# Scores of the text layers as two 64-row products, and routing of the experts in three parts

## The chip, the cores and the metric

The kernel runs on one core of a Trainium2 chip. The metric is the device time of one execution in microseconds. Three runs of the kernel before gave 704.38, 704.43 and 705.04 us; the median is 704.43 us.

## The reference

Sixteen samples, each an image of 128x128 (64 patches) and a text of 77 tokens, all in float32:

- a patch embedding with two noisy linear layers, and an embedding of the text tokens;
- four text layers: layer norm, attention with 8 heads of 16 dimensions over 77 tokens with a causal mask and a padding mask, layer norm, a gelu network of 512;
- one joint attention over the 141 tokens of each sample with a sparse mask, gated by a linear map;
- a mixture of 16 experts, of which each token takes the three with the highest sigmoid score plus bias, beside a shared expert that all tokens take:

```python
scores = jnp.einsum('bqhd,bkhd->bhqk', q, k) * scale
scores = jnp.where(mask, -jnp.inf, scores)
attn = jax.nn.softmax(scores, axis=-1)
...
x = x + ctx @ Wo[l] + bo[l]
...
_, sel = jax.lax.top_k(affinity + expert_bias, TOP_K)
sel_aff = jnp.take_along_axis(affinity, sel, axis=1)
gating = sel_aff / (sel_aff.sum(axis=-1, keepdims=True) + 1e-09)
```

The expert stage gives, for each token, the shared expert's `down(silu(gate)*up)` plus the same of the three chosen experts, each weighted by its normalised score.

## The kernel before

Tokens lie in 18 tiles of 128 (8 of images, 10 of text). Every engine has its own program, written out in order; they meet at semaphores. There is no planner.

**Text attention.** A layer has 16 units, one for a sample. Keys are transposed, 128 channels on the partitions (8 heads x 16). GpSimd spreads them (`spread_keys`, L574): for every head a copy of the 77 key columns in which only that head's 16 rows are not zero, so 616 columns for 8 heads. One product of the unit's 77 queries with such columns then gives the scores of all heads side by side. `unit_scores` (L415 to 424) does this in two halves of 4 heads, 308 columns each, into two PSUM banks, all 128 rows; the mask is added to each half by a bf16 product with 97 rows (L421). TensorE runs a float32 product as two instructions. `attend_pe` (L478) issues in slot i: the scores of unit i, the eight transposes of unit i-1 (L443), the products with the values of unit i-2 (L460), and the transpose of the context of unit i-3 (L515). VectorE takes the row maxima (L544) and subtracts them (L551), ScalarE takes the exponential (L531) and moves the transposed probabilities out of PSUM (L526). GpSimd may spread the keys of unit b once the scores of unit b-2 are done. Slots 3 and 4 also carry products of the image embedding, slots 11 and 12 those of the output projection, `project`.

**Joint attention.** 24 units. Two of three are as in the text layers with 71 keys (L419). The third is a pair of two samples' 64 image tokens (`pair_scores`, L426): two products with 64 stationary columns each, whose outputs are partitions 0 to 63 and 64 to 127 of one bank (L430), then the masks with 128 columns (L435).

**Routing.** Logits (L1185), a sigmoid on ScalarE (`affinities`, L951), then on VectorE `routing(part, stage)` in 8 stages: bias and `max` (L1579, L1581), `max_index` (L1585), comparisons (L1589), sums, the normalising, and the gates as a high and a low half (L1606, L1607). Part 0 has 13 tiles and is done ahead of the experts; part 1 has 5 tiles, one stage in each of the steps r = 1 to 8. TensorE transposes the gates, one instruction a tile (L1206), ScalarE moves them out (L972).

**Experts.** Six chunks of 3 tiles by 17 steps (16 experts, the shared one last), 102 steps. In step r TensorE does two products `gate` and `up`, each as three float32r instructions (L1214 to L1216), the spreading of the gates over the partitions (`select`, L1241), and the `down` product of step r-2. Between lie `silu` (L980, ScalarE), two multiplications on VectorE (L1621, L1631; the shared expert has one and a memset), and the split into a high half (L989, ScalarE) and a low half (L819, GpSimd). In step 0 TensorE does `gate` and `up`, then waits for the gates, transposes those of 13 tiles, waits for ScalarE, and goes on with `select`. The first 13 steps are written out, then comes a loop over pairs of chunks.

Of the kernel before, what the change touches and what calls it, by code (L numbers as in the profile page):

```python
# [53 lines left out]
E = 16  # L54
# [23 lines left out]
ROUTE_PARTS = [(0, sum(nt for _, nt in OUT_GROUPS[:OUT_EARLY])), (sum(nt for _, nt in OUT_GROUPS[:OUT_EARLY]), TILES)]  # L78
LOGIT_BANKS, GATE_BANKS = (6, 4), (4, 5, 6, 7, 7, 7)
# [33 lines left out]
C_PAIR, C_SIDE = 505, 569  # L113
C_ALL = 571
# [37 lines left out]
HEAD = 13  # L152
# [39 lines left out]
def build(nc, a, out):  # L192
    ctx = ExitStack()
    with ctx:
# [15 lines left out]
        head_mask = const[:, C_HEAD:C_HEAD + NH]  # L210
        eps_t = sb("eps_t", [P, TILES])
# [178 lines left out]
        def kview(slot, nk):  # L390
            return k_exp[:, slot, 0:NH * nk].rearrange("p (h k) -> p h k", h=NH)
# [23 lines left out]
        def unit_scores(i, u):  # L415

            for half in range(2):
# [3 lines left out]
                last = nc.tensor.matmul(dst, u.mask_l[:, 0:u.nq],  # L421
                                        u.mask_r.unsqueeze(1).broadcast_to([u.mask_r.shape[0], 4, u.nk]),
# [55 lines left out]
        def attend_pe(pe, units, group_size, at, kexp_at, spare, project, added, before=lambda i: None,  # L478
                      after=lambda i: None):
            n = len(units)  # L480
            for i in range(n + 3):
                if i < n:
# [4 lines left out]
                    (pair_scores if u.pair else unit_scores)(i, u)  # L487
# [82 lines left out]
        def spread_keys(slot, nk, parts):  # L570

            at, dst = 0, kview(slot, nk)
            for col, n in parts:
                last = nc.gpsimd.tensor_tensor(  # L574
                    dst[:, :, at:at + n], kT[:, col:col + n].unsqueeze(1).broadcast_to([P, NH, n]),
                    head_mask.unsqueeze(2).broadcast_to([P, NH, n]), ALU.mult)
# [116 lines left out]
        def _(pool):  # L693
# [22 lines left out]
            with pool.Fori(0, LAYERS) as l:  # L716
                for b in range(B):
# [7 lines left out]
                    spread_keys(b % 2, S_TXT, [(T0 + b * S_TXT, S_TXT)])  # L725
# [100 lines left out]
        def _(act):  # L826
# [136 lines left out]
            affinities(0)  # L963
            for g in range(OUT_EARLY, NO):
                norm_out(OUT_GROUPS[g], base + NA + g + 2, OUT_BANKS[g])
            affinities(1)
# [3 lines left out]
            def take_gates(g):  # L970
                act.wait_ge(gT_psum, g + 1)
                nc.scalar.activation(gateT[0:2 * E, group_cols(OUT_GROUPS[g])],  # L972
                                     ps[0:2 * E, GATE_BANKS[g], 0:OUT_GROUPS[g][1] * P], ACT.Copy).then_inc(gT_sb, 1)

            def expert_act(c, r):
                if taken(c, r):
# [13 lines left out]
                if isinstance(c, int) and c == 0 and r in (10, 12):  # L990
                    take_gates(OUT_EARLY + (r - 10) // 2)
# [9 lines left out]
        def _(pe):  # L1001
# [195 lines left out]
            logits(0)  # L1197
            for g in (4, 5):
                norm_transpose(pe, OUT_GROUPS[g], base + NG + g + 1, OUT_BANKS[g])
            pe.wait_ge(hT_sb, hbase + NA + NO)  # L1200
            logits(1)
# [535 lines left out]
```

## Time and profile before

| | |
|---|---|
| median of three runs | 704.43 us |
| the profiled execution | 705.76 us, of which the span of the trace is 703.9 us |
| TensorE matmul busy | 643.8 us |
| VectorE, ScalarE, GpSimd busy | 470.0, 323.0, 331.7 us |
| TensorE's granted clock, mean of the span | 0.964 |

The profiled execution is 1.33 us above the median and 1.86 us above its own span. The busy time of TensorE is that of overlapping instructions with modelled ends, so the distance between starts says more than a duration. Granted clock 1.0 is 2.4 GHz and 0.5 is 1.2 GHz.

### The profile page before, as it was taken

How to read it: one execution, taken by the hardware profiler on the slowest of the kernel's cores; microseconds unless marked ns; L12 is line 12 of the kernel's file. 1: busy time of each engine (PE TensorE's matmuls, PEld its weight loads, DVE VectorE, ACT ScalarE, POOL GpSimd, SP SyncE). 2: the span in 40 equal slices, each digit the busy share in tenths (PEclk: the TensorE clock that was granted, in tenths of full speed). 3: DMA queues.
4: the chain of work that ended last, by engine and by line, in shares of the span. 5: the costliest groups of instructions: out<-in, count | busy, mean ns of one | idle time of the engine just before them, and what ended most of it. 6: DMA issues, size and time to landing. Idle time of an engine off the chain costs nothing.

```text
span 703.9 us, 14154 instructions
## 1 busy us (share of the span) xinstructions
PE 643.8 (91%) x4848; PEld 537.0 (76%) x4848; DVE 470.0 (67%) x1218; ACT 323.0 (46%) x586; POOL 331.7 (47%) x358
## 2 busy tenths in 40 slices
PE   0489999999999999999996989998779999999997
PEld 0268877788777887678874458887769999999996
DVE  3856767667666676766768346688876666666664
ACT  2124463344633445435462245664455555555553
POOL 6643325533335333353245065555535555555554
PEclk9979999999999999999999899998589999999999
DMA  8000001000010000100001001110000000000000
GB/s 268 16 13 1 2 5 42 11 0 0 4 41 11 0 0 4 41 0 0 0 0 45 1 0 47 47 46 12 1 0 2 13 2 11 0 11 11 1 13 12
DMA packets 11982, 12.95 MB, mean 18 GB/s; under 512 B 2489, under 2 KB 9993, under 8 KB 11818
## 3 DMA queue, kind: packets, MB, share of 16 engines
q1 hardware_dynamic: 10186, 10.46, 5.1%
q10 hardware_dynamic: 1440, 1.40, 0.6%
q0 software_dynamic: 320, 0.63, 0.3%
q8 instruction: 19, 0.31, 0.2%
q14 instruction: 17, 0.14, 0.1%
HBM read 11.31 MB, written 1.18 MB: 18 GB/s over the span
## 4 chain that ended last, share of the span: by engine, by line
PE 79%; DVE 11%; POOL 5%; issue 3%; ACT 1%; DMA 1%; POOLq 0%; DVEq 0%; SPq 0%; ACTq 0%
PE ps L460 12%; PE ps L419 11%; PE ps L1214 8%; PE ps L1216 7%; PE ps L1215 7%; PE ps L443 7%; PE ps L1110 4%; DVE x_norm L602 3%; PE ps L421 3%; PE ps L1241 2%; PE ps L1079 2%; POOL rstd L611 2%; PE ps L630 2%; POOL x_tok L699 2%; PE ps L1016 1%
## 5 line engine op out<-in xcount | busy, mean ns | idle before, releaser
L574 POOL TENSOR_TENSOR k_exp<-kT,const 128x616 f32<-128x616 f32 (+1 forms) x96 | 99.0, 1040 | 138.7 <-PE ps L421 92.1
L819 POOL TENSOR_TENSOR hg_lo<-qT,hg_hi 128x384 fp32r<-128x384 f32 x102 | 104.1, 1021 | 82.8 <-ACT hg_hi L989 82.8
L419 PE MATMUL ps<-k_exp,qT 128*77 128x308 f32 (+1 forms) x320 | 106.1, 419 | 0.9 <-DVE v_pair L1516 0.9
L544 DVE TENSOR_REDUCE neg_max<-ps 77x8 f32<-77x616 f32 (+2 forms) x88 | 68.3, 776 | 55.2 <-PE ps L421 51.0
L526 ACT ACTIVATE probsT<-ps 77x616 f32<-77x616 f32 (+2 forms) x88 | 59.1, 672 | 98.4 <-PE ps L443 89.7
L1621 DVE TENSOR_TENSOR qT<-qT,ps 128x384 f32<-128x384 f32 x102 | 56.5, 554 | 53.3 <-ACT qT L980 44.9
L980 ACT ACTIVATE qT<-ps 128x384 f32<-128x384 f32 x102 | 50.2, 492 | 84.3 <-PE ps L1216 84.3
L531 ACT ACTIVATE probs<-probs 77x616 f32<-77x616 f32 (+2 forms) x88 | 61.7, 701 | 48.4 <-DVE probs L551 47.9
L460 PE MATMUL ps<-v_txt,probsT 77*77 77x68 f32 (+3 forms) x1024 | 78.3, 229 | 0.3
L460 PEld LDWEIGHTS ps<-v_txt,probsT 77*77 77x77 f32 x1024 | 76.6, 149 | 1.1 <-DVE ctx_sb_t L564 1.1
L551 DVE TENSOR_TENSOR probs<-ps,neg_max 77x616 f32<-77x616 f32 (+2 forms) x88 | 68.4, 777 | 3.0
L1214 PE MATMUL ps<-h_hi,w_lo 128*128 (+1 forms) x204 | 69.7, 341 | 0.0
L1216 PE MATMUL ps<-h_lo,w_hi 128*128 (+1 forms) x204 | 68.8, 337 | 0.0
L1215 PE MATMUL ps<-h_hi,w_hi 128*128 (+1 forms) x204 | 68.8, 337 | 0.0
L443 PEld LDWEIGHTS ps<-const,probs 77*77 77x77 f32 (+1 forms) x640 | 54.4, 147 | 15.4 <-issue 5.7
L1631 DVE TENSOR_TENSOR qT<-qT,ps 128x384 f32<-128x384 f32 x96 | 53.3, 555 | 13.0 <-PE ps L1241 3.6
L602 DVE TENSOR_SCALAR x_norm<-x_tok,mv,rstd 128x128 f32<-128x128 f32 x118 | 46.6, 499 | 21.7 <-POOL rstd L611 21.7
L443 PE MATMUL ps<-const,probs 77*77 77x77 f32 (+1 forms) x640 | 57.5, 233 | 3.4 <-ACT probs L531 2.8
L617 PE MATMUL ps<-const,x_norm 128*128 128x128 f32 x120 | 23.1, 314 | 33.5 <-DVE x_norm L602 32.4
L989 ACT ACTIVATE hg_hi<-qT 128x384 fp32r<-128x384 f32 x102 | 52.7, 516 | 0.8 <-DVE wait_carrier L1625 0.4
L419 PEld LDWEIGHTS ps<-k_exp,qT 128*77 128x77 f32 x320 | 42.8, 155 | 13.4 <-issue 1.7
L609 POOL TENSOR_TENSOR veps<-mv,eps_t 128x3 f32<-128x3 f32 (+2 forms) x36 | 7.3, 204 | 90.3 <-DVE mv L595 90.3
(182 smaller groups left out, 1285.5 us busy)
## 6 DMA issues: line engine op xcount, KB each, us to landing
w_stage<-in_w_exp SPq DMA_DIRECT2D x17, 192.0 KB, 2.4
w_t<-in_w SPq DMA_DIRECT2D x8, 256.0 KB, 2.7
out_tokens<-x_tok SPq DMA_DIRECT2D x6, 192.0 KB, 2.1
patches<-in_patches SPq DMA_DIRECT2D x1, 1024.0 KB, 11.4
w_qkv_t<-in_w_qkv SPq DMA_DIRECT2D x4, 192.0 KB, 2.3
row<-in_row SPq DMA_DIRECT2D x4, 192.0 KB, 3.5
x_norm<-in_pos SPq DMA_DIRECT2D x1, 576.0 KB, 9.4
jrow<-in_jrow ACTq DMA_DIRECT2D x1, 328.0 KB, 7.4
```

Of the source, the lines that this page charges most:

```text
L419: nc.tensor.matmul(dst, qT[:, u.qcol:u.qcol + u.nq], u.kslot[:, 4 * half:4 * half + 4, 0:u.nk], start=True, stop=False, skip_group_check=True)
L443: last = nc.tensor.transpose(ps[0:u.nk, 4 + h // 4, (h % 4) * u.nq:(h % 4 + 1) * u.nq], probs[0:u.nq, j % 2, h // 4, (h % 4) * u.nk:(h % 4 ...
L460: last = nc.tensor.matmul(ps[0:u.nq, 6, lo * VW:(h + 1) * VW], probsT[0:u.nk, j % 2, h // 4, (h % 4) * u.nq:(h % 4 + 1) * u.nq], u.vals[0: ...
L531: nc.scalar.activation(probs[0:u.nq, i % 2, :, 0:4 * u.nk], probs[0:u.nq, i % 2, :, 0:4 * u.nk], ACT.Exp).then_inc(probs_sb, 1)
L544: nc.vector.tensor_reduce(neg_max[0:u.nq, i % 2, :].rearrange("p (a h) -> p a h", a=2), scores_at(i, u).rearrange("p a (h k) -> p a h k", ...
L551: nc.vector.tensor_tensor(probs[0:u.nq, i % 2, :, 0:4 * u.nk].rearrange("p a (h k) -> p a h k", h=4), scores_at(i, u).rearrange("p a (h k) ...
L574: last = nc.gpsimd.tensor_tensor(dst[:, :, at:at + n], kT[:, col:col + n].unsqueeze(1).broadcast_to([P, NH, n]), head_mask.unsqueeze(2).br ...
L602: last = nc.vector.tensor_scalar(x_norm[:, t, :], x_tok[:, t, :], mv[:, t, 0:1], rstd[:, t:t + 1], ALU.subtract, ALU.mult)
L819: nc.gpsimd.tensor_tensor(hg_lo[:, r % 2, :], hg_t[:, r % 2, :], hg_hi[:, r % 2, :].bitcast(F32), ALU.subtract).then_inc(hglo_sb, 1)
L1214: nc.tensor.matmul(dst, w_lo[:, e, w * D:(w + 1) * D], x_hi, start=start, stop=False)
L1215: nc.tensor.matmul(dst, w_hi[:, e, w * D:(w + 1) * D], x_hi, start=False, stop=False)
L1216: return nc.tensor.matmul(dst, w_hi[:, e, w * D:(w + 1) * D], x_lo, start=False, stop=stop)
```

## The change

1. `kview(..., 4)` gives the text units a key tile of 4 x 77 = 308 columns. `spread_keys` gets a mask of 4 columns, `half_mask`: column j is 1 in the rows of head j and of head j+4. Rows 0 to 63 then hold the keys of heads 0 to 3, rows 64 to 127 those of heads 4 to 7, in the same columns. `half_scores` multiplies rows 0 to 63 of queries and keys into one bank, rows 64 to 127 into the other, and then adds both masks. The joint attention stays as it was.
2. Routing has three parts, of 4, 9 and 5 tiles. Only the first is done ahead of the experts. The stages of the second come in steps 1 to 8, of the third in steps 9 to 14. The gates of the first 4 tiles are transposed in step 1, those of the other five groups in steps 9, 11, 13, 15 and 17, all into bank 7.
3. The shared expert is the first of each 17 steps. Step 0 needs no gates. 20 steps are written out ahead of the loop instead of 13.

```diff
@@ constants
-ROUTE_PARTS = [(0, sum(nt for _, nt in OUT_GROUPS[:OUT_EARLY])), (sum(nt for _, nt in OUT_GROUPS[:OUT_EARLY]), TILES)]
-LOGIT_BANKS, GATE_BANKS = (6, 4), (4, 5, 6, 7, 7, 7)
+ROUTE_GROUPS = [(0, 1), (1, OUT_EARLY), (OUT_EARLY, NO)]
+ROUTE_PARTS = [(sum(nt for _, nt in OUT_GROUPS[:a]), sum(nt for _, nt in OUT_GROUPS[:b])) for a, b in ROUTE_GROUPS]
+LOGIT_BANKS, GATE_BANK = (6, 3, 4), 7
+ROUTE_STEPS = {**{r: [(1, r - 1)] for r in range(1, 9)}, 9: [(2, 0)], 10: [(2, 1)], 11: [(2, 2), (2, 3)], 12: [(2, 4)],
+               13: [(2, 5), (2, 6)], 14: [(2, 7)]}
+GATE_STEPS = {9: 1, 11: 2, 13: 3, 15: 4, 17: 5}
-HEAD = 13
+HEAD = 20
@@ text units
+        half_mask = const[:, C_HEAD4:C_HEAD4 + 4]
-            return [Unit(S_TXT, S_TXT, T0 + b * S_TXT, kview(b % 2, S_TXT), v_txt[:, b],
+            return [Unit(S_TXT, S_TXT, T0 + b * S_TXT, kview(b % 2, S_TXT, 4), v_txt[:, b],
+        def half_scores(i, u):
+            for half in range(2):
+                rows = slice(64 * half, 64 * half + 64)
+                nc.tensor.matmul(ps[0:u.nq, 2 * (i % 2) + half, 0:4 * u.nk], qT[rows, u.qcol:u.qcol + u.nq],
+                                 u.kslot[rows, :, 0:u.nk], start=True, stop=False, skip_group_check=True)
+            for half in range(2):
+                last = nc.tensor.matmul(ps[0:u.nq, 2 * (i % 2) + half, 0:4 * u.nk], u.mask_l[:, 0:u.nq],
+                                        u.mask_r.unsqueeze(1).broadcast_to([u.mask_r.shape[0], 4, u.nk]),
+                                        start=False, stop=True, skip_group_check=True)
+            last.then_inc(scores_psum, 1)
-                    spread_keys(b % 2, S_TXT, [(T0 + b * S_TXT, S_TXT)])
+                    spread_keys(b % 2, S_TXT, [(T0 + b * S_TXT, S_TXT)], half_mask)
@@ ScalarE, experts
-                    if r == 0:
-                        for g in range(OUT_EARLY):
-                            take_gates(g)
+                    if isinstance(c, int) and c == 0 and r == 1:
+                        take_gates(0)
-                if isinstance(c, int) and c == 0 and r in (10, 12):
-                    take_gates(OUT_EARLY + (r - 10) // 2)
+                if isinstance(c, int) and c == 0 and r - 1 in GATE_STEPS:
+                    take_gates(GATE_STEPS[r - 1])
@@ TensorE, experts
+                e = (e - 1) % (E + 1)
+                    if first and r == 1:
+                        pe.wait_ge(aff_sb, len(ROUTE_PARTS))
                     split_product(ps[:, 2 + r % 2, 0:CHUNK], 1, e, h_hi[:, tok], h_lo[:, tok]).then_inc(up_psum, 1)
-                    if r == 0:
+                    if first and r == 1:
                         pe.wait_ge(gates_sb, 1)
-                        pe.wait_ge(aff_sb, 2)
-                        for g in range(OUT_EARLY):
-                            transpose_gates(g)
-                        pe.wait_ge(gT_sb, OUT_EARLY)
+                        transpose_gates(0)
+                        pe.wait_ge(gT_sb, 1)
-                if isinstance(c, int) and c == 0 and r in (9, 11):
-                    g = OUT_EARLY + (r - 9) // 2
-                    pe.wait_ge(gates_sb, 2)
+                if first and r in GATE_STEPS:
+                    g = GATE_STEPS[r]
+                    pe.wait_ge(gates_sb, 2 if g < OUT_EARLY else 3)
                     pe.wait_ge(gT_sb, g)
                     transpose_gates(g)
@@ VectorE, experts
-                    shared = r % (E + 1) == E
+                    shared = r % (E + 1) == 0
-                if isinstance(c, int) and c == 0 and 1 <= r <= 8:
-                    routing(1, r - 1)
+                if isinstance(c, int) and c == 0:
+                    for part, stage in ROUTE_STEPS.get(r, ()):
+                        routing(part, stage)
```

## Rows read from the trace of the kernel before

**Rows 1.** The page: busy time of each engine, with its share of the span.

```profile
PE 643.8 (91%) x4848; PEld 537.0 (76%) x4848; DVE 470.0 (67%) x1218; ACT 323.0 (46%) x586; POOL 331.7 (47%) x358
```

**Rows 2.** The page: the chain that ended last, shares by engine.

```profile
PE 79%; DVE 11%; POOL 5%; issue 3%; ACT 1%; DMA 1%; POOLq 0%; DVEq 0%; SPq 0%; ACTq 0%
```

**Rows 3.** Timeline, one text unit: start us, us, engine, line, operation, tiles.

```profile
242.66 0.30 PE L421 MATMUL ps<-txt_mask,mask_l_bf 97*77 97x308 bf16 x1
...
244.42 0.27 PE L515 MATMUL ps<-const,ctx_sb_t 77*128 77x77 f32 x1
...
244.52 0.68 PE L419 MATMUL ps<-k_exp,qT 128*77 128x308 f32 x2
...
244.66 0.72 ACT L531 ACTIVATE probs<-probs 77x616 f32<-77x616 f32 x1 [0.43 <-DVE probs L551]
...
245.04 0.30 PE L421 MATMUL ps<-txt_mask,mask_l_bf 97*77 97x308 bf16 x1
...
245.70 0.30 PE L421 MATMUL ps<-txt_mask,mask_l_bf 97*77 97x308 bf16 x1
...
245.83 0.71 PE L443 MATMUL ps<-const,probs 77*77 77x77 f32 x8
```

**Rows 4.** Chain in order of time, start of a layer's attention: start us, us, what.

```profile
131.83 0.14 issue
...
134.02 0.11 issue
```

**Rows 5.** Timeline, a pair unit of the joint attention.

```profile
449.08 0.28 PE L515 MATMUL ps<-const,ctx_sb_t 77*128 77x77 f32 x1
...
449.30 1.08 PE L430 MATMUL ps<-k_exp,qT 128*64 128x256 f32 x8
...
450.31 0.39 PE L435 MATMUL ps<-pair_mask,ident_bf 128*128 128x256 bf16 x2
...
450.54 0.70 PE L443 MATMUL ps<-const,probs 77*71 77x77 f32 x8
```

**Rows 6.** Chain in order of time, from routing to the first gates.

```profile
505.04 0.29 DVE kT L1579
...
505.36 1.10 DVE top L1581 x13
...
506.49 1.99 DVE place L1585 x14
...
513.92 2.97 PE ps L1206 x13
...
517.45 0.44 PE ps L1241
```

**Rows 7.** Timeline, TensorE in the first two expert steps.

```profile
509.84 0.52 PE L1214 MATMUL ps<-h_hi,w_lo 128*128 128x384 f32 x1
...
510.48 0.52 PE L1216 MATMUL ps<-h_lo,w_hi 128*128 128x384 f32 x1
...
518.95 0.34 PE L1214 MATMUL ps<-h_hi,w_lo 128*128 128x384 f32 x1
```

**Rows 8.** Timeline, VectorE in steps 1 to 3, stages of 5 tiles between.

```profile
520.18 0.37 DVE L1579 TENSOR_TENSOR kT<-kT,jrow 128x80 f32<-128x80 f32 x1
...
521.10 0.55 DVE L1621 TENSOR_TENSOR qT<-qT,ps 128x384 f32<-128x384 f32 x1
...
523.06 0.55 DVE L1621 TENSOR_TENSOR qT<-qT,ps 128x384 f32<-128x384 f32 x1
```

**Rows 9.** Chain in order of time, steps 8 and 9 of the experts.

```profile
531.30 0.17 PE ps L1241
...
533.04 0.17 PE ps L1241
...
533.74 0.22 PE ps L1206 x2
```

**Rows 10.** Windows: stretch, PE, PEld, DVE, ACT, POOL busy (count), granted clock, DMA, GB/s.

```profile
500.00:506.00 6.00, 5.49 (x25) 4.69 (x24) 5.14 (x20) 0.73 (x2) 4.88 (x6) 0.50 0.01 1
```

More of the change, by code:

```diff
@@ L112 @@
 C_IOTA = 489
-C_PAIR, C_SIDE = 505, 569
-C_ALL = 571
+C_PAIR, C_SIDE, C_HEAD4 = 505, 569, 571
+C_ALL = 575
 PAD_ROW = 96
@@ L388, in build, with kview @@
         s_out = sem("s_out")
-        def kview(slot, nk):
-            return k_exp[:, slot, 0:NH * nk].rearrange("p (h k) -> p h k", h=NH)
+        def kview(slot, nk, heads=NH):
+            return k_exp[:, slot, 0:heads * nk].rearrange("p (h k) -> p h k", h=heads)
         def text_units():
-            return [Unit(S_TXT, S_TXT, T0 + b * S_TXT, kview(b % 2, S_TXT), v_txt[:, b],
+            return [Unit(S_TXT, S_TXT, T0 + b * S_TXT, kview(b % 2, S_TXT, 4), v_txt[:, b],
                          mask_l_bf[0:PAD_ROW + 1, :], txt_mask[0:PAD_ROW + 1, b, :],
@@ L486, in attend_pe @@
                         pe.wait_ge(shifted_sb, at(i - 1))
-                    (pair_scores if u.pair else unit_scores)(i, u)
+                    (pair_scores if u.pair else half_scores if u.kslot.shape[1] == 4 else unit_scores)(i, u)
                 before(i)
@@ L568, in attend_dve, with spread_keys @@
                 beside(i)
-        def spread_keys(slot, nk, parts):
-            at, dst = 0, kview(slot, nk)
+        def spread_keys(slot, nk, parts, mask=head_mask):
+            heads = mask.shape[1]
+            at, dst = 0, kview(slot, nk, heads)
             for col, n in parts:
                 last = nc.gpsimd.tensor_tensor(
-                    dst[:, :, at:at + n], kT[:, col:col + n].unsqueeze(1).broadcast_to([P, NH, n]),
-                    head_mask.unsqueeze(2).broadcast_to([P, NH, n]), ALU.mult)
+                    dst[:, :, at:at + n], kT[:, col:col + n].unsqueeze(1).broadcast_to([P, heads, n]),
+                    mask.unsqueeze(2).broadcast_to([P, heads, n]), ALU.mult)
                 at += n
@@ L1205, in transpose_gates @@
                     r = ROUTE_TILES.index(t0 + k)
-                    last = nc.tensor.transpose(ps[0:2 * E, GATE_BANKS[g], k * P:(k + 1) * P],
+                    last = nc.tensor.transpose(ps[0:2 * E, GATE_BANK, k * P:(k + 1) * P],
                                                gates[:, r, :].bitcast(F32), ident)
@@ L1219, in expert_pe @@
                 k, e = divmod(r, E + 1)
+                e = (e - 1) % (E + 1)
+                first = isinstance(c, int) and c == 0
                 if r == ROUND:
-                    pe.wait_ge(gT_sb, NO)
                     pe.wait_ge(hlo_sb, NO)
@@ L1245, in expert_pe @@
                     kj, ej = divmod(j, E + 1)
+                    ej = (ej - 1) % (E + 1)
                     pe.wait_ge(hglo_sb, c * ROUND + (j + 1))
-                    if ej == 0 and kj >= 1:
+                    if ej == E and kj >= 1:
                         pe.wait_ge(final_sb, c * 2 + kj)
+                        if first:
+                            pe.wait_ge(gT_sb, NO)
                     split_product(ps[:, 6 + kj % 2, 0:CHUNK], 2, ej, hg_hi[:, j % 2, :], hg_lo[:, j % 2, :],
-                                  start=(ej == 0), stop=(ej == E)).then_inc(d_psum, 1)
-                if isinstance(c, int) and c == 0 and r in (9, 11):
-                    g = OUT_EARLY + (r - 9) // 2
-                    pe.wait_ge(gates_sb, 2)
+                                  start=(ej == E), stop=(ej == E - 1)).then_inc(d_psum, 1)
+                if first and r in GATE_STEPS:
+                    g = GATE_STEPS[r]
+                    pe.wait_ge(gates_sb, 2 if g < OUT_EARLY else 3)
                     pe.wait_ge(gT_sb, g)
@@ L1617, in expert_dve @@
                     dve.wait_ge(silu_sb, c * ROUND + (r + 1))
-                    shared = r % (E + 1) == E
-                    if shared:
+                    shared = r % (E + 1) == 0
+                    if shared and r >= 2:
                         dve.wait_ge(hglo_sb, c * ROUND + (r - 1))
```

11 lines of the change are left out of this document (7 added, 4 removed).

## The prediction

> **What bounds the kernel now.** I read the busy times first: TensorE 643.8 of 703.9 us, the next engine 470.0 [rows 1]. Then the chain that ended last: TensorE holds 79% of it, VectorE 11% [rows 2]. So time is taken out by fewer or shorter TensorE stretches, and in a few places where TensorE waits. The change touches 64 text units and the head of the experts, so I read one text unit in the timeline. The reader is to see that TensorE's instructions follow each other without a hole: the second mask product starts at 242.66 and again at 245.70, a unit each 3.04 us. Within it the stretch from the context transpose (244.42) to the next unit's head transposes (245.83) is 1.41 us: 0.10 to the first scores, 0.52 for the two instructions of 308 columns (244.52 to 245.04), then the mask, the second half (0.66 with the mask before it, so 0.14 for a mask), and the last mask 0.13 [rows 3]. One float32 instruction over 308 columns thus costs 0.26 us, four of them 1.04 us.
>
> **Part 1a, the two 64-row products.** The number of instructions stays: four over 308 columns. They cost less only if the products in rows 0 to 63 and 64 to 127 run at the same time. No row of before has products that differ in rows; the nearest are the pair units, which differ in output columns. There eight instructions of 256 columns (0.26 x 256/308 = 0.216 us each, 1.73 in a row) take 1.01 us, from 449.30 to 450.31 [rows 5]. That is four times 0.216 = 0.865 and 0.145 more: two by two they run together. I take the same for the 64-row products. The price of going in and out of the divided array is in the same rows: transpose to first product 0.22 us (449.08 to 449.30) against 0.10 in a text unit [rows 3, 5], and the 0.145. The masks afterwards cost 0.23 for two of 256 columns (450.31 to 450.54), what the text unit's 0.13 to 0.14 a piece give for that width; here 0.28. The new stretch is 0.22 + 2 x 0.26 + 0.145 + 0.28 = 1.165 us, against 1.41 to 1.42: 0.25 to 0.26 us less a unit; I take 0.26.
>
> The Trainium skill, "TensorEngine Tiling (Array Packing)", section Tiling Modes, says that changing the tiling mode drains TensorE. It speaks against this change, since each unit changes twice; the trace agrees, with the 0.265 us of rows 5. By its sentence that small contract dimensions give "up to 2x", the whole 0.52 us would be gained, which rows 5 do not give to the pair units.
>
> Bounds: nothing paid for going in and out gives 0.52 us a unit; twice the pair's price gives 0. I stay with the nearest row, the pair.
>
> **Part 1b, what is late next.** From the start of the second mask (242.66) the maxima, the subtraction and the exponential end at 244.66 + 0.72 = 245.38, 2.72 later [rows 3]. Where TensorE waited for an exponential it went on 0.10 to 0.14 after it [rows 4]; say 2.82. The transposes of unit i need this, and stand two slots behind in the order: M(i) being the start of the second mask of unit i, flip(i) >= M(i) + 2.82, and M(i) comes one slot of TensorE's work W, less 0.14, after flip(i-2). So two slots cannot be shorter than W + 2.82 - 0.14. With W = 3.04 - 0.26 = 2.78 that is 2.73 a slot: below 2.78, so TensorE still bounds, by a hair. VectorE's own work in a slot (two passes of 0.80, and the small ones of unit i-2) fits. At a layer's start it does not: TensorE already waits for the first exponential (0.14 at 131.83) and for the second (0.11 at 134.02) [rows 4]. Unit 0's gain goes forward, since the chain starts earlier; those of units 1 and 2 fill a wait. So 14 of 16 units pay: 14 x 0.26 x 4 layers = 14.6 us; I take off 0.1, since in slots 11 and 12 VectorE also adds the projection: **14.5 us**.
>
> **Part 1c, GpSimd.** It writes 308 columns where it wrote 616. It is idle half of the span [rows 1] and off the chain there, so I count nothing; it gives some cover for unit 1's keys, which come later than TensorE now wants them otherwise.
>
> **Part 2, the head of the experts.** Now VectorE starts routing of 13 tiles at 505.04; TensorE has the first step's products done early (last instruction starts 510.48) and waits till 513.92 to transpose 13 gates (2.97 us), then for ScalarE, until `select` at 517.45 [rows 6, 7]. The second step's two products, its `select`, and then step 2 begins at 518.95 [rows 7]. After the change step 0 needs no gates, and the second step follows at once. The clock is at 0.50 there, the 1.2 GHz level, though TensorE was busy 5.49 of 6 us [rows 10]; an instruction is 0.32 (two from 509.84 to 510.48) [rows 7]. Six more: the last ends at 510.48 + 7 x 0.32 = 512.72. Routing 4 tiles instead of 13 ends far earlier: the rows scale with the tiles where they are 13 small instructions (1.10 and 1.99 us) [rows 6]; with 4.5 us in all it ends at 509.5, so nobody waits. Four transposes at 2.97/13 = 0.23 give 513.64; ScalarE's move and its two hand-overs took 517.45 - 516.89 = 0.56 for 3 tiles, with 4 some 0.66: `select` at 514.3, its 0.32, step 2 at 514.6. **Gain 4.35 us** at step 2. Should the clock have risen by then it is 0.6 more; should it stay low through step 2, some 1.4 less.
>
> What is given back in steps 1 to 17. (a) 14 gates are transposed there instead of 5, each 0.11 (two in 0.22) [rows 9]: 9 x 0.11 = 1.0 us. (b) VectorE. A step of TensorE takes 1.74 us (531.30 to 533.04) [rows 9]; VectorE's own two products with their gap make 1.12 (521.10 to 522.2), and a stage of 5 tiles is 0.92 for stage 0 (520.18 to 521.10) and 1.96 - 1.12 = 0.84 for stage 1 (521.10 to 523.06) [rows 8]. So 5 tiles overrun two steps by 0.3 and 0.2. With 9 tiles stage 0 gains 4 x 1.10/13 = 0.34 and stage 1 4 x 1.99/13 = 0.61: overruns 0.6 and 0.8, and the later ones hover about zero. That is 0.9 more, of which I leave 0.6 to TensorE because the two steps between a product and its use give some slack; part 2's stages in steps 9 to 14 again overrun, two of them doubled up, but beside the transposes: 0.3. (c) The gates of part 1 are finished at the end of step 8 and wanted in step 9, those of part 2 in 14 and 15: 0.3 us of waiting. (d) The last expert is now an ordinary one: a product of 0.55 [rows 8] in place of the memset, then the whole chain to the end: 0.5. Sum 4.35 - 1.0 - 0.9 - 0.3 - 0.5 = **1.65 us**. The order of experts and the 20 steps written out cost nothing that I can see: as many instructions, as many turns of the loop.
>
> **Sum.** 14.5 + 1.65 = 16.15 us. The profiled execution took 705.76, so 689.6 for one like it; it stands 1.33 above the median, from which 704.43 - 16.15 = **688.3 us**.
>
> **Rivals.**
> - *Not together.* Row halves run one after the other. For: no row shows them; both halves send their sums down the same output columns to the same partitions, which the pair's products do not. Then the price of dividing is paid for nothing: 0.22 + 1.04 + 0.145 + 0.28 = 1.685 against 1.42, 0.265 us more a unit, 14.8 in all: 704.43 + 14.8 - 1.65 = 717.6 us, slower. It decides as soon as less than half of the 0.52 us overlaps. Against: rows 5.
>   The Trainium skill, "TensorE: Matmul & The Clock Gate", Part 3, has products in different row groups start some 4 ns apart, 3.07 times as fast with four: against this rival; no run here shows it yet.
> - *Dividing by rows is free.* For: part of the pair's price may belong to dividing the columns alone. W = 2.52, and now part 1b's chain bounds: (2.52 + 2.68)/2 = 2.60, 0.44 a unit. (0.52 + 13 x 0.44) x 4 = 25.0 us: 677.8 us.
> - *The chain behind the scores bounds already*, at 2.9 a slot, since the 0.05 us between 2.73 and 2.78 is small beside what ScalarE's and VectorE's extra work in some slots adds, or dividing costs double. Half of 14.5 is left: 695.5 us.
> - *The split of routing brings nothing*: VectorE's overrun takes the 4.35 back. 690.0 us; inside the forecast's own range.
>
> **How the numbers follow.** Forecast 0.60, free division 0.15, chain or dearer division 0.14, not together 0.10, the change without effect 0.01. A change below 0.2% (1.4 us) cannot be told from none. Faster 0.89, same 0.01, slower 0.10. The forecast's own range is 685 to 692; 8 in 10 takes in the free division and the chain: 677 to 697.
>
> **What would show it.** In the timeline of a text unit the 64-row products should start in twos some 10 ns apart, 0.26 us between twos, and units of pure attention should be 2.78 us apart; 3.3 would be the first rival, 2.6 the second. In slots 5 to 10 of a layer TensorE should have no wait for the exponential. In the experts, step 2 should begin 4 to 5 us earlier against step 0, of which 1.5 to 2 should be left by step 20; GpSimd's spreading should take under 0.8 us. The forecast is wrong if the 64-row instructions have starts in a single file.

## The result and the profile after

The changed kernel takes 686.93 us (median of 4, 686.69 to 689.70) beside 704.73 of the kernel before on the same chip. The ratio is 0.9755, interval 0.9728 to 0.9781: 17.3 us less, where 16.15 were forecast. The two profiled executions are 686.72 and 705.76 us, their spans 684.9 and 703.9, so the traces differ by 19.0 us.

The page of the changed kernel: busy times, chain by engine, and the group of GpSimd's spreading (busy us, mean ns of one | idle before):

```profile
PE 627.1 (92%) x4848; PEld 516.8 (75%) x4848; DVE 467.5 (68%) x1231; ACT 322.7 (47%) x587; POOL 297.4 (43%) x358
...
PE 79%; DVE 10%; POOL 5%; issue 4%; ACT 1%; DMA 0%; POOLq 0%; DVEq 0%; SPq 0%
...
L594 POOL TENSOR_TENSOR k_exp<-kT,const 128x308 f32<-128x308 f32 (+1 forms) x96 | 65.7, 693 | 155.3 <-PE ps L440 108.4
```

TensorE is as far ahead of the other engines as in [rows 1, 2], with 16.7 us less to do, and one spreading takes 0.69 us on average. One text unit in the timeline of the changed kernel, to be laid beside [rows 3]:

```profile
235.44 0.26 PE L534 MATMUL ps<-const,ctx_sb_t 77*128 77x77 f32 x1
...
235.63 0.75 PE L437 MATMUL ps<-k_exp,qT 64*77 64x308 f32 x4
...
235.68 0.72 ACT L550 ACTIVATE probs<-probs 77x616 f32<-77x616 f32 x1 [0.43 <-DVE probs L570]
...
236.31 0.47 PE L440 MATMUL ps<-txt_mask,mask_l_bf 97*77 97x308 bf16 x2
...
236.62 0.72 PE L462 MATMUL ps<-const,probs 77*77 77x77 f32 x8
```

From the context transpose to the head transposes it is 235.44 to 236.62, 1.176 us in the trace's nanoseconds; forecast 1.165. The other units of the text layers have 1.165 to 1.182 there, and 1.412 to 1.427 in the kernel before. The four 64-row instructions start in twos: 7 ns between the two of a pair, 0.32 us from pair to pair, and 0.36 to the mask. A unit of plain attention takes 2.79 us (forecast 2.78).

The head of the experts in the changed kernel, beside [rows 6, 7]: the gates of 4 tiles are transposed from 495.75, ScalarE moves them at 496.84, `select` starts at 497.48, and the second step's product follows at 497.76.

```profile
495.75 1.05 PE L1227 MATMUL ps<-const,gates 128*32 128x128 f32 x4
...
496.84 0.59 ACT L993 ACTIVATE gateT<-ps 32x512 fp32r<-32x512 f32 x1 [1.32 <-PE ps L1227]
497.48 0.44 PE L1263 MATMUL ps<-gateT,select 128*128 128x384 f32 x1 [0.68 <-ACT gateT L993]
...
497.76 0.34 PE L1235 MATMUL ps<-h_hi,w_lo 128*128 128x384 f32 x1
```

Where the 19.0 us went, from the moments at which the two traces signal the same semaphore (scores, up products, last product):

| stretch | us less |
|---|---|
| before the first unit's scores | 2.04 |
| first to last scores of the four text layers, 3.23 + 3.25 + 3.26 + 3.25 | 12.99 |
| last scores of a layer to the first of the next | 0.54 + 0.93 + 0.91 |
| last text layer to the joint layer | -0.44 |
| joint attention | 0.0 |
| head of the experts, to step 2 | 4.23 |
| steps 2 to 20 | -1.75 |
| step 20 to the last step | 0.05 |
| last expert | -0.48 |

The -0.44 is clock: the same six products took 5.33 us instead of 4.87 there. TensorE stood at 0.50 for 6.8 us in both traces, but the products met 5.2 us of it instead of 4.3.

The first row is in part chance. Eleven of the traced kernels have the same program as the changed one up to the first unit's scores, and TensorE starts these anywhere from 40.7 to 44.1 us; VectorE's first `x_norm`, which the gathers set, lies anywhere from 18.4 to 21.1.

### The profile page after: what moved, and what is told of

It reads as the page before. It is cut to its first block, busy times and chain, and to the rows that moved or that the text cites. A ratio compares the mean times of both kernels' runs of the same rounds, so it can differ in the third digit from the quotient of the medians.

```text
span 684.9 us, 14170 instructions
## 1 busy us (share of the span) xinstructions
PE 627.1 (92%) x4848; PEld 516.8 (75%) x4848; DVE 467.5 (68%) x1231; ACT 322.7 (47%) x587; POOL 297.4 (43%) x358
## 4 chain that ended last, share of the span: by engine, by line
PE 79%; DVE 10%; POOL 5%; issue 4%; ACT 1%; DMA 0%; POOLq 0%; DVEq 0%; SPq 0%
PE ps L479 13%; PE ps L1235 8%; PE ps L1237 8%; PE ps L1236 8%; PE ps L462 7%; PE ps L437 6%; PE ps L1130 5%; PE ps L440 3%; DVE x_norm L622 3%; PE ps L1263 2%; POOL rstd L631 2%; PE ps L426 2%; PE ps L1099 2%; PE ps L650 2%; POOL x_tok L719 1%
## 5 line engine op out<-in xcount | busy, mean ns | idle before, releaser
L594 POOL TENSOR_TENSOR k_exp<-kT,const 128x308 f32<-128x308 f32 (+1 forms) x96 | 65.7, 693 | 155.3 <-PE ps L440 108.4
L1646 DVE TENSOR_TENSOR qT<-qT,ps 128x384 f32<-128x384 f32 x102 | 56.5, 554 | 52.7 <-ACT qT L1001 44.1
L1656 DVE TENSOR_TENSOR qT<-qT,ps 128x384 f32<-128x384 f32 x96 | 53.2, 555 | 10.8 <-PE ps L1263 1.4
L622 DVE TENSOR_SCALAR x_norm<-x_tok,mv,rstd 128x128 f32<-128x128 f32 x118 | 46.0, 493 | 21.1 <-POOL rstd L631 21.1
L637 PEld LDWEIGHTS ps<-const,x_norm 128*128 128x128 f32 x120 | 15.6, 163 | 43.5 <-issue 22.2
L437 PE MATMUL ps<-k_exp,qT 64*77 64x308 f32 x256 | 47.8, 450 | 0.0
```

Source lines behind the costliest of these rows:

```text
L437: nc.tensor.matmul(ps[0:u.nq, 2 * (i % 2) + half, 0:4 * u.nk], qT[rows, u.qcol:u.qcol + u.nq], u.kslot[rows, :, 0:u.nk], start=True, stop= ...
L594: last = nc.gpsimd.tensor_tensor(dst[:, :, at:at + n], kT[:, col:col + n].unsqueeze(1).broadcast_to([P, heads, n]), mask.unsqueeze(2).broa ...
L622: last = nc.vector.tensor_scalar(x_norm[:, t, :], x_tok[:, t, :], mv[:, t, 0:1], rstd[:, t:t + 1], ALU.subtract, ALU.mult)
```

## Experiments

Line numbers in the profiles are those of each kernel's own file.

**1. The two halves of the change alone.** `text_only` is the kernel before with the text units' part:

```diff
-                    unit_scores(i, u)
+                    half_scores(i, u)        # keys spread over 308 columns, in text layers
```

> The kernel before with the text layers' half of the change alone (64-row products, 308 spread columns); routing and the order of experts as before. My theory: all of the 19.0 us but what the head and the tail of the experts gave (4.22 less 1.75 less 0.47, so 2.0) comes from here: 17.0 us, so 687.7 us beside 704.7. The prediction's own sum gives 14.5, 690.2. A rival says that routing in three parts gave as good as nothing: then 686.9, no different from the changed kernel.

Measured 690.55 us, ratio 0.9779 (0.9758 to 0.9801), 15.6 us less than before, where 17.0 were expected from the traces and 14.5 by the prediction's sum.

`route_only` is the changed kernel with the text units as they were:

```diff
-                    half_scores(i, u)
+                    unit_scores(i, u)        # 616 columns again
```

> The changed kernel with the text units as in the kernel before (128-row products over 616 spread columns); routing in three parts and the shared expert first stay. My theory: head 4.22 less 1.75 in the loop less 0.47 at the tail, 2.0 us faster than before: 702.7 us. The prediction's step gives 1.65, 703.1. The rival (VectorE's overrun takes it all back) gives 704.7.

Measured 702.86 us, ratio 0.9962 (0.9951 to 0.9974): 2.7 us less, more than the forecast's 1.65, and its interval leaves "nothing" out. The two parts add up to 18.3 where both together gave 17.3, inside their intervals. `text_only`'s profiled execution was the longest of its four (694.17 us; the others 688.51 to 690.83). In it the third layer's units 2 and 3 took 4.88 and 5.23 us instead of 3.23 and 3.73, 3.15 us in all: TensorE's clock was at 0.50 from 211.6 to 218.4 us. That comes back in experiment 4.

**2. Is it the overlap?** `mask_between` puts a mask product between the two 64-row products:

```diff
-            for half in range(2): <64-row product>
-            for half in range(2): <mask product>
+            for half in range(2): <64-row product>; <mask product>
```

> The changed kernel with one change of order in a text unit: first half's product, its mask, second half's product, its mask, so that the two 64-row products never stand side by side. As many instructions of the same sizes. My theory: the gain is the overlap alone. Without it the four score instructions take 4 x 0.26 = 1.04 us instead of 0.64, and the array is entered and left twice; the pair units' extra of 0.12 + 0.145 is then paid twice: stretch 1.165 + 0.40 + 0.15 to 0.27, 1.7 to 1.8 us, 0.55 to 0.67 more a unit, of which 14 of 16 units a layer pay: 31 to 38 us over the changed kernel, 718 to 725 us, slower than the kernel before. Rival: row halves start as soon as the row half they stand in is free, whatever stands between, so that the order does not matter: 687 us. Second rival: going in and out costs nothing by itself: 0.38 us a unit more, 708 us.

Measured 731.83 us, ratio 1.0372 (1.0355 to 1.0389): by the ratios 43 us more than the changed kernel. Its timeline:

```profile
253.45 0.26 PE L533 MATMUL ps<-const,ctx_sb_t 77*128 77x77 f32 x1
...
253.65 0.74 PE L437 MATMUL ps<-k_exp,qT 64*77 64x308 f32 x2
...
254.31 0.33 PE L439 MATMUL ps<-txt_mask,mask_l_bf 97*77 97x308 bf16 x1
...
254.57 0.74 PE L437 MATMUL ps<-k_exp,qT 64*77 64x308 f32 x2
...
255.24 0.33 PE L439 MATMUL ps<-txt_mask,mask_l_bf 97*77 97x308 bf16 x1
```

One 64-row product alone, two passes of 308 columns, keeps the array from 253.65 to 254.31, 0.66 us, where two such passes of the full array take 0.52 [rows 3]: the divided array costs 0.14. Two of the products side by side take the same time (235.63 to 236.31 above, 0.68). And from a mask to the next 64-row product it is 0.26 against 0.14 for the mask alone: 0.12 for going in. A plain slot is 3.58 us, 0.79 more than 2.79. That is 0.52 for the lost overlap and 0.27 for one more time in and out, which are the pair units' 0.12 and 0.145 [rows 5]. So 731.83 us lies above the 718 to 725 expected. My expectation had 0.40 for the overlap, because the 0.64 us it took off 1.04 held the price of going out besides the products' own 0.52. Price and gain of part 1a are thereby each measured: 0.52 - 0.27 = 0.25 a unit.

**3. Is GpSimd's spreading free?** At the start of a layer VectorE normalises three tiles (`x_norm`) beside the spreading of the first unit's keys. The kernel before:

```profile
206.53 1.22 POOL L574 TENSOR_TENSOR k_exp<-kT,const 128x616 f32<-128x616 f32 x1
206.60 1.75 DVE L602 TENSOR_SCALAR x_norm<-x_tok,mv,rstd 128x128 f32<-128x128 f32 x3 [0.51 <-POOL rstd L611]
```

The changed kernel:

```profile
197.46 0.70 POOL L594 TENSOR_TENSOR k_exp<-kT,const 128x308 f32<-128x308 f32 x1
197.53 1.23 DVE L622 TENSOR_SCALAR x_norm<-x_tok,mv,rstd 128x128 f32<-128x128 f32 x3 [0.51 <-POOL rstd L631]
```

The three instructions take 0.52 us less, as the spreading does. After them in VectorE's order comes `qT`, the queries, and TensorE waits for it. The waits of TensorE there (us in all, times, longest), in the kernel before, the changed one and, as the third row, `spread_twice2`, which is explained below:

```profile
PE ps L1016 <- DVE qT L1409: 0.8, 1, 0.8
...
PE ps L1036 <- DVE qT L1434: 0.3, 1, 0.3
...
PE ps L1041 <- DVE qT L1439: 0.7, 1, 0.7
```

`spread_twice2` gives GpSimd its old amount of work and leaves TensorE's as in the changed kernel:

```diff
             if heads == 4:
+                nc.gpsimd.tensor_tensor(<columns 308 to 616 of the slot>, kT..., mask..., ALU.mult)
```

> The changed kernel with GpSimd writing each text layer's 308 spread columns twice, the first time to columns nobody reads, so that one spreading takes about 1.4 us again where it takes 0.70 and TensorE's work is as in the changed kernel. My theory: at a layer's start VectorE's normalisation of k runs beside the spreading of the first unit and is held up by it, 0.52 us a layer, and as much before the first layer; that alone returns: 4 x 0.5 + 0.5 = 2.5 us, 689.4 us; a little more if the second unit's keys come late again. Rival (the prediction's step: GpSimd is off the path, the 0.5 us had another cause, the clock or a transfer): 686.9 us, no change.

Measured 688.93 us, ratio 0.9759 (0.9740 to 0.9778). The medians stand 2.0 us apart, but their ratios to the kernel before do not differ, so the total does not decide; the trace does:

```profile
200.61 0.70 POOL L594 TENSOR_TENSOR k_exp<-kT,const 128x308 f32<-128x308 f32 x1
200.68 1.63 DVE L627 TENSOR_SCALAR x_norm<-x_tok,mv,rstd 128x128 f32<-128x128 f32 x3 [0.51 <-POOL rstd L636]
201.27 0.70 POOL L599 TENSOR_TENSOR k_exp<-kT,const 128x308 f32<-128x308 f32 x1
```

`x_norm` is back at 1.63. One of its instructions takes 0.33 us alone, 1.24 when it starts 0.07 after a spreading of 1.22, and 0.72 after one of 0.70: it ends 0.09 after the spreading does. Here two of the three meet one (0.72 and 0.74). The stretch from the last scores of a layer to the first of the next tells what that is worth:

| last scores to first scores, us | layer 1 to 2 | 2 to 3 | 3 to 4 |
|---|---|---|---|
| kernel before, `route_only` (616 columns) | 38.03, 38.13 | 38.35, 38.34 | 38.34, 38.34 |
| changed kernel | 37.49 | 37.42 | 37.43 |
| `spread_twice2` | 37.68 | 37.82 | 37.82 |
| `text_only` and six more with the changed kernel's text units | 37.62 to 37.73 | 37.42 to 37.44 | 37.42 to 37.44 |

Ahead of layers 3 and 4 doubled spreading costs 0.40 and 0.39 us, and `x_norm` is 0.40 longer there. The 0.92 us that the change gained at each of the two are 0.53 of this and 0.39 of the first unit's own scores (1.54 us up to their signal, now 1.15). Ahead of layer 2 the times scatter from trace to trace, and 37.68 is among the values of the kernels with one spreading. Of the 2.5 us expected the traces thus show 0.8; ahead of the first layer they can't tell, since `spread_twice2` stands 2.99 us behind the changed kernel there and its first `x_norm` already comes 3.0 us later. So GpSimd was not off the path: it held VectorE, and TensorE waits for VectorE at a layer's start. The Trainium skill, "SBUF — State Buffer", section "SBUF: two separate sides", says that VectorE and GpSimd share a pair of ports, which for some kinds of VectorE instruction one of the two locks for a whole instruction; these rows agree.

**4. What does the chain behind the scores allow?** `no_mask` leaves the mask products of the text units out, so that TensorE's work in a slot is shorter:

```diff
-            for half in range(2): <mask product>
```

> The changed kernel without the two mask products of each text unit (the masks are left out of the scores; nothing else). TensorE's work in a slot falls by their 0.28 us, from 2.79 to 2.51. The prediction's part 1b says that then maxima, subtraction and exponential bind: (2.51 + 2.68)/2 = 2.60 us a slot of plain attention, with TensorE waiting for the exponential in every slot; 14 units a layer x 4 x 0.19 and the first unit's 0.28 = 11.8 us less than the changed kernel: 675.1 us. Rival: the chain has more slack than I counted, TensorE still sets the slot at 2.51 to 2.52: 14 x 4 x 0.28 + 1.1 = 16.8 us less, 670.1 us. Second rival (third of the prediction's): the chain is at 2.79 already: 2.75 or more a slot and hardly any gain, 685 us.

Measured 692.81 us, ratio 0.9804 (0.9778 to 0.9830): less work and yet, by the ratios, 3.5 us above the changed kernel. Plain slots did fall, to 2.55 us, with TensorE's instructions following each other without a hole, so TensorE still sets them: the formula that gave 2.60 was dear, and the rival "chain binds already" is out. But in layers 2 to 4 units 2 to 4 took 4.5, 6.5 and 5.5 us instead of 3.2, 3.7 and 3.7, in layer 1 4.3, 5.5 and 3.5. This is read from the longest of the four executions (701.74 us, mean clock 0.933); the other three took 689.09 to 694.39 us at 0.940 to 0.949, so the clock fell in them too, and less. The windows of `no_mask` at the second layer's start (length, busy us of PE, PEld, DVE, ACT, POOL, granted clock, DMA share, GB/s):

```profile
129.00:132.00 3.00, 1.67 (x16) 1.12 (x17) 2.70 (x5) 1.73 (x3) 2.99 (x2) 1.00 0.23 66
132.00:135.00 3.00, 3.00 (x26) 2.83 (x26) 1.01 (x3) 1.28 (x2) 0.00 (x0) 0.54 0.00 0
```

TensorE waited 1.7 us for two exponentials, and then its clock stood at 0.50, the 1.2 GHz level, for 13.6 us (6.8 in layer 1). `mask_early_only` keeps the masks in the first five units of each layer and leaves them out after:

```diff
+            for half in range(2 if i <= 4 else 0): <mask product>
```

> The changed kernel with the mask products left out from the sixth unit of each text layer on, and kept in the first five (no_mask left them all out: plain slots fell from 2.79 to 2.55 us, but TensorE, busy 1.67 of 3 us while it waited for the first exponential, was at 0.50 of its clock for the 13 us after, in each layer). Theory: what costs there is the wait at a layer's start. With the first units as in the changed kernel the clock stays at 1.00 and 10 slots a layer give 0.24: 9.6 us less, 677.3 us. Rival: the shorter slots themselves, or the missing bf16 products, bring the clock down; then it falls later in the layer too, 5 to 6 us for each fall, and the time is 687 us or above.

Measured 680.47 us (680.31 to 681.96), ratio 0.9635 (0.9620 to 0.9651). The first slots are those of the changed kernel (1.07, 3.30, 3.23, 3.73), the plain ones after 2.55, and the clock does not fall. By the ratios that is 8.5 us under the changed kernel, in the traces 6.0 us over the four layers; 9.6 were expected. Two of the later slots became longer, 3.36 and 3.02 us instead of 2.79, because TensorE waits for the exponential in them. Three of TensorE's rows, and the exponential that the second of them needs:

```profile
141.38 0.78 PE L462 MATMUL ps<-const,probs 77*77 77x77 f32 x8 [0.73 <-ACT probs L550]
...
145.70 0.72 ACT L550 ACTIVATE probs<-probs 77x616 f32<-77x616 f32 x1 [0.28 <-DVE probs L570]
...
146.48 0.78 PE L462 MATMUL ps<-const,probs 77*77 77x77 f32 x8
...
163.24 0.78 PE L462 MATMUL ps<-const,probs 77*77 77x77 f32 x8 [0.40 <-ACT probs L550]
```

In both slots VectorE has other work ahead of the maxima, of the image embedding and of the projection. Where TensorE waits it goes on 0.05 us after the exponential's end. In the plain slots between, without a wait, the exponential ends 0.06 us before the transposes (146.42, 146.48): at 2.55 us a slot the chain is just in time, and nothing is spare. In the changed kernel the distance is 0.22 (236.40, 236.62).

So neither shorter slots nor the missing bf16 products bring the clock down later in a layer, not even with a wait of 0.73 us. What is left is the layer's start. There `no_mask` differs in two things at once, a longer wait and no mask products beside it, and this pair of runs does not separate them.

**5. The same halving in joint attention.** `joint_half` does it for the 24 joint units; pair units become eight products in quarters of the array:

```diff
-                                     u.kslots[k][:, 4 * half:4 * half + 4, 0:u.nk],
+                                     u.kslots[k][rows, :, 0:u.nk],     # rows 0-63, 64-127; qT[rows, ...]
```

> The changed kernel with the joint layer's attention done the same way: keys spread over four heads a row half, 64-row products; in the pair units rows and columns are both halved, eight products of 64x64. Now a text unit of it has four instructions of 284 columns (0.24 each) and a pair unit eight of 256 in 1.01 us, two by two. Theory: row halves run together there as in the text layers, 0.48 less the 0.27 for going in and out = 0.21 us a text unit, and the pair's eight run four by four, 0.43 less; 8 x (2 x 0.21 + 0.43) = 6.9 us, of which the chain of the exponential (2.60 a slot, against 2.53 wanted) lets 5.3 through: 681.6 us. Rival: no more than two tiles run at a time, the pair units give nothing: 16 x 0.21 = 3.4 us, 683.5. Second rival: joint attention is bound elsewhere (VectorE, ScalarE's extra moves): 686.9.

Six executions gave 688.19 to 720.25 us, median 716.83, none near the 681.6 expected, and this scatter is the finding: the mean granted clock went from 0.963 down to 0.909 with it. `joint_even`, the same with routing spread as in experiment 6, was at 717.70 in all five (716.61 to 718.19), ratio 1.0171 (1.0158 to 1.0184), clock 0.91.

> Both at once: joint attention with halved keys and the evenly spread routing. They touch different stretches, so the gains add: 5.3 + 0.8 = 6.1 us, 680.8 us; by the rivals of the two 3.4, 683.5, or nothing, 686.9.

The windows of `joint_even`:

```profile
398.00:400.00 2.00, 1.00 (x11) 0.32 (x10) 1.85 (x3) 0.32 (x1) 2.00 (x1) 1.00 0.00 0
400.00:402.00 2.00, 1.50 (x10) 1.38 (x12) 0.93 (x2) 0.55 (x2) 1.68 (x3) 0.57 0.00 0
402.00:404.00 2.00, 2.00 (x10) 1.12 (x9) 0.40 (x1) 1.00 (x2) 0.00 (x0) 0.50 0.00 0
404.00:480.00 76.00, 76.00 (x508) 58.40 (x508) 32.88 (x67) 28.97 (x58) 21.96 (x35) 0.50 0.11 30
```

After the gap at the start TensorE is busy 76.00 of 76 us, and all the while at 0.50: three units take 13.9 us. The profiled execution of `joint_half` is the fastest of the six, one with a short fall: there the clock came back after 10.2 us, under the same products. The same three units take 7.91 at full clock (8.46 in the changed kernel), and a pair's eight products 0.59 us up to its mask, so four quarters do run at once. There the two stretches at the start were these:

```profile
400.00:402.00 2.00, 0.50 (x7) 0.36 (x6) 1.93 (x4) 0.68 (x1) 2.00 (x1) 1.00 0.00 0
402.00:404.00 2.00, 1.93 (x14) 0.97 (x13) 0.45 (x2) 1.20 (x2) 0.86 (x3) 0.74 0.00 0
```

with a wait of 1.50 us for the first exponential. In the changed kernel that wait is 1.08 us, and its clock stays at 1.00. `joint_fill` puts products that nobody reads into it:

```diff
+                    if i == 1 and u.pair:
+                        for _ in range(5):
+                            nc.tensor.matmul(ps[:, 4, 0:256], ident[:], <ident twice, 256 columns>, start=True, stop=True)
```

> joint_half (joint attention with halved keys) with five more products of 128 rows by 256 columns (0.216 us each, 1.08 in all) that nobody reads, put behind the second unit's scores, where TensorE waited 1.50 us for the first exponential and was busy 0.50 of 2 us; there joint_half's clock fell to 0.50, in most of its executions for the rest of joint attention. Theory: the wait brings the clock down; filled, it stays at 1.00, joint attention goes at 7.91 us for three units instead of 8.46, 8 x 0.55 = 4.4 us less: 682.5 us, and no execution near 717. Rival: products that use half or a quarter of the array keep the clock from being granted; then it falls as before, 688 to 717 us.

Measured 683.40 us (683.23 to 683.82 in five executions), ratio 0.9679 (0.9666 to 0.9693), with none near 717. Its timeline:

```profile
398.02 0.39 PE L455 MATMUL ps<-pair_mask,ident_bf 128*128 128x256 bf16 x2
398.25 2.32 PE L510 MATMUL ps<-const 128*128 128x256 f32 x10
400.41 0.70 PE L463 MATMUL ps<-const,probs 77*71 77x77 f32 x8
```

The clock is 1.00 in every stretch of 2 us from 398 to 410, and the units go at 3.02, 2.61 and 2.28. Against the changed kernel joint attention is 3.4 us shorter in the traces, of 4.4 expected. A float32 product is two instructions of 0.216 us, which I had counted as one: the fill is 2.16 us, not 1.08, and the second unit takes 3.69 us instead of 3.32. A shorter fill was not tried. That the quarters of the array alone do not bring the clock down is shown: the same products ran at full clock once the wait was filled, here and in the five executions of `fill_even` below. The gap at the start is what decides, though the fill puts work of the full array into it as well as ending it.

**6. Can the rest of the head's gain be kept?** `even_route` halves the two heavy first stages of the nine tiles over four steps and shifts the rest:

```diff
-ROUTE_STEPS = {**{r: [(1, r - 1)] for r in range(1, 9)}, 9: [(2, 0)], 10: [(2, 1)], ...
-GATE_STEPS = {9: 1, 11: 2, 13: 3, 15: 4, 17: 5}
+ROUTE_STEPS = {1: [(1, 0.0)], 2: [(1, 0.5)], 3: [(1, 1.0)], 4: [(1, 1.5)], 5: [(1, 2)], ... 16: [(2, 7)]}
+GATE_STEPS = {11: 1, 13: 2, 15: 3, 17: 4, 18: 5}
```

> The changed kernel with the nine tiles' routing spread more evenly: its two heavy first stages each over two steps of the expert loop, part 2 in steps 11 to 16, the gates' transposes in 11, 13, 15, 17 and 18. Theory: in the changed kernel the two steps beside the heavy stages last 2.12 and 2.55 us instead of 1.75, 1.17 us of VectorE's overrun; halved, a stage of 4 or 5 tiles overruns by 0.1 or so: 0.8 us come back, 686.1 us. Rival: the slack between a product and its use is spent either way, so the overrun only moves: 686.9 us.

Measured 687.13 us, ratio 0.9748 (0.9729 to 0.9767): no different. The steps of 2.12 and 2.55 us became 1.75, and steps 18 and 19 went from 1.75 to 2.37 and 2.73. `route_two` keeps part 1's end in step 8 by doubling up short stages:

```diff
+ROUTE_STEPS = {..., 5: [(1, 2), (1, 3)], 6: [(1, 4)], 7: [(1, 5), (1, 6)], 8: [(1, 7)], 9: [(2, 0)], ...
```

> The changed kernel with the first two stages of routing nine tiles halved over four steps of the expert loop, and its short stages doubled up (2 with 3, 5 with 6), so that part 1 is done in step 8 as before; part 2 and the transposes of the gates stay where they are. even_route had taken the overrun out of the early steps (2.12 and 2.55 us became 1.76 and 1.75) and had given it back in three late ones (2.37 and 2.73 instead of 1.75 and 1.75), where its gates came late. Theory: without the late gates the 1.17 us of the early steps come back less what the doubled stages overrun, 0.2 to 0.4: 0.8 us less, 686.1 us. Rival: the doubled stages overrun as much as the split took out: 686.9.

Measured 689.82 us, ratio 0.9757 (0.9737 to 0.9778). The early steps are 1.75 again, two later ones 3.34 and 2.45 instead of 1.79 and 2.19. Its profiled execution also shows units 2 and 3 of the third layer at 4.89 and 5.23 us, with the clock at 0.50 from 210.7 to 217.5 us after waits of the usual length. `fill_even`, the last:

> joint_fill (the best so far, 683.4 us) with routing placed once more: part 1 as in even_route (its two first stages halved, one piece a step up to step 10, its gates transposed in 11, 13 and 15), part 2 in steps 11 to 15 with its short stages doubled up, its gates in 17 and 18. even_route was 1.17 us ahead after the early steps and lost as much in steps 18 and 19, where part 2's gates, done in step 16, came late; route_two lost it in steps 8 and 9 (3.34 and 2.45 us against 1.79 and 2.19), where part 1's gates came late. Theory: with both finished a step before they are wanted, 0.8 of the 1.17 us stay: 682.6 us. Rival: VectorE has too much to do up to step 18 for any order, so the early gain is given back in whichever steps come last: 683.4 us.

Measured 684.07 us, ratio 0.9692 (0.9672 to 0.9712), and steps 2 to 20 took 34.93 us, against 34.48 in the changed kernel, 34.70 in `even_route` and 35.11 in `route_two`. So the rival's 683.4 us is the nearer one, but its reason, that VectorE has too much to do, is not what the traces show. From step 2 to step 18 `even_route` takes 29.60 us and `fill_even` 29.84, against 30.98 in the changed kernel, so up to there the whole early gain is kept. Both lose 1.6 us in steps 18 and 19 (2.37 and 2.73 us, 2.37 and 2.72), although `fill_even` has VectorE finish the gates in step 15 and `even_route` in step 16. What TensorE waits for there is ScalarE:

```profile
527.89 0.46 ACT L999 ACTIVATE gateT<-ps 32x384 fp32r<-32x384 f32 x1
...
528.50 0.41 PE L1241 MATMUL ps<-hg_hi,w_lo 128*128 128x384 f32 x1 [0.73 <-ACT gateT L999]
```

Both kernels transpose the last two groups of gates in steps 17 and 18, one right after the other and into the same bank 7. The second has to wait till ScalarE has moved the first, and the `down` product that starts the second chunk, which writes bank 7 too, waits for the last move, which ScalarE makes only after step 19's `silu` and high half. The changed kernel and `route_two` have the last group in step 17, and their steps 18 and 19 take 1.75. An order with the even stages and the last transpose in step 17 or earlier was not run; by these numbers I estimate that 1.1 to 1.4 us are still there. `route_two` lost its gain in steps 8 and 9, where TensorE waits 1.2 us for GpSimd's low half and 0.7 for ScalarE's move of gates. The best kernel run, of those with all masks in place, is `joint_fill`.

## Why the prediction was right, point by point

- **Part 1a** holds to a hundredth or two: stretch 1.165 to 1.182 (1.165), with 0.52 for the overlap and 0.27 for in and out shown by `mask_between`. One detail was off: from pair to pair it is 0.32 us, not 0.26, so that part of the 0.145 lies between the passes and not behind them. The nearest row, that of the column pairs, had the right price for rows too, and both extreme rivals (not together, free) fell.
- **Part 1b** gave the right slot (2.79) and the right verdict, that TensorE still bounds. "By a hair" was 0.05 us a slot. Of the 0.22 us between exponential and transposes the hand-over takes 0.05 or 0.06, which leaves 0.16 over two slots, 0.08 a slot. The 2.72 us of the chain were right (2.71); what was dear is the hand-over, 0.10 to 0.14 at a layer's start [rows 4] and 0.05 in its middle. The 14.5 us are right partly by luck: inside the layers it is 12.99 us, 0.25 for each of 13 units a layer and not 0.26 for 14, and the four first units, whose gain was counted like the others', give 0.36 to 0.39 each, 1.5 in all: 14.5.
- **Part 1c** is the step that failed. "Off the chain there, so I count nothing" looked at who waits for GpSimd's result, and not at who runs beside it. Ahead of layers 3 and 4 the shorter spreading gave 0.53 us each, and ahead of the first unit a VectorE instruction pair beside it is 0.52 shorter: 1.6 us. `spread_twice2` gives back 0.8 of it, as much as it lengthens VectorE; the 0.52 of the first layer rests on the two traces alone. The rest of the 2.04 before the first unit, its own 0.36 apart, is not the change's doing as far as the traces tell: 0.36 in the gathers' timing, and 0.8 in a clock that rose earlier.
- **Part 2, head.** 4.23 for 4.35. Four transposes took 1.09 to ScalarE's start (0.91), the move 0.64 (0.66). The clock was still at 0.50, as assumed, and rose just before step 2 came. That it does so is not fixed: in `text_only` it rose only at 508.6 us, and step 0 to step 2 took 10.8 us there instead of the 9.2 of the kernel before.
- **Given back.** Steps 2 to 8 cost 0.87, steps 9 to 19 0.89: 1.76, where (a), (b) and (c) made 2.2. The first two stages of nine tiles show as steps of 2.12 and 2.55 us, overruns of 0.4 and 0.8 where 0.6 and 0.8 stood. (d) 0.48 for 0.5. So 2.5 us were left by step 20, where the prediction looked for 1.5 to 2; its fourth rival, that the overrun takes all back, is out by `route_only`.
- **Sum.** 14.5 was 14.5 from the units and 1.6 from GpSimd; 1.65 was 2.0 in the trace and 2.7 (1.8 to 3.5) alone. The forecast of 688.3 stood 1.4 us high, and the term that was set to nothing is of that size. The differences of gathers and clock, which change from trace to trace, are as large, so that the sum comes so near is in part luck.
- None of the rivals named the fall of the clock at a layer's start. One of the changed kernel's four executions (689.70, mean clock 0.965 instead of 0.970) may be such a case; its trace was not taken.

## What to carry to other kernels

Before an engine's work is counted as free, look at which instructions of its neighbour begin within it: a GpSimd instruction 0.5 us shorter made VectorE's beside it 0.5 us shorter, on the path at a layer's start. When a stage is made faster, the place to look next is its start, where TensorE now waits longer: behind a wait of 1.5 us the clock stayed low for 10 us in one trace and for 82 in another; filling it with idle products kept a gain of 3.4 us that without them became a loss of up to 30. Dividing the array costs 0.27 us for each time in and out, so divided products belong side by side. And when a gain made early is gone at the end, look at the step where it goes before blaming the total: by their traces `even_route` and `fill_even` lost theirs to the place of one transpose.

## What the runs showed of the hardware

- Row halves of the array run at the same time although both send their sums to the same partitions (two banks): starts 7 ns apart, and two products take as long as one alone, 0.68 and 0.66 us. A float32 pass of 308 columns is followed by the next after 0.32 us there, after 0.26 in the full array. Quarters run together too: eight products of 64x64 with 256 columns in 0.59 us with the price of going out.
- TensorE's clock has two levels that can both last under the same instructions. With joint attention halved it stayed at 0.50 through 76.00 of 76 busy us in `joint_even` and at 1.00 in `joint_fill`, whose instructions on TensorE up to the experts differ by the ten of the fill. The Trainium skill, "TensorE: Matmul & The Clock Gate", Part 1, has sustained activity bring the clock back to full; those 76 us do not show that, and the measurement decides. In `joint_half`'s trace the clock did come back after 10.2 us, under the same products on TensorE. Why it came back in one and not in the other, no run here tells.
- A fall after a wait need not happen each time: the third layer's start had slots of 1.07 and 3.30 us and two waits of 0.61 and 0.35 us in nine of the traces, and the clock fell in `text_only` and `route_two` and in none of the other seven.
